# A transformer layer on eight cores: LN1, V and first Q/K in slots of one tile, the first expert's weights requested earlier, LN2 items skewed between the engines

### What is the reference?

```python
# x: (8, 2048, 1024); c: (8, 1024); heads 16 x 64; experts 8, hidden 4096, top 2
mod = (silu(c) @ wmod).reshape(8, 6, 1, -1)          # sa, ca, ga, sb, cb, gb
ga = (2 * (ga >= 0) - 1) * max(abs(ga), 0.25)        # gb likewise
h = layernorm(x) * (1 + ca) + sa
# attention: a second layer norm with gamma, beta; qkv; causal softmax; W_o
xn = layernorm(h) * ln_gamma + ln_beta
Q, K, V = split((xn @ W_qkv.T).reshape(b, t, 16, 192))
x = x + ga * (softmax(causal(Q @ K.T / 8)) @ V @ W_o.T)
h = layernorm(x) * (1 + cb) + sb
# mixture of experts: gates from h, the expert's input is layernorm(h)
top_vals, top_idx = top_k(h @ Wg, 2);  gate = softmax(top_vals) * alpha[top_idx]
y = sum over the two experts e of
      gate_e * (gelu((layernorm(h) * ln_w[e] + ln_b[e]) @ fc1[e] + fc1_b[e]) @ fc2[e] + fc2_b[e])
x = x + gb * y
```

### Which lines change?

The front is one loop of 32 slots on each engine: in slot s, VectorE makes statistics of tile s and applies LN1 to tile s-2; ScalarE squares s-2, normalises s-4 (rsqrt for pairs of tiles) and copies V of s-11; TensorE transposes a group in two halves, makes V of tile s-10, and one Q or K product. `hn` has eight buffers instead of four, `xr` six instead of eight. GpSimd clears the Q/K buffers before it requests W_v and W_qk. In the `l2` items t and h are made for i-2 (was i-1), the copy for i-3 (was i-2), the normalisation and logits for i-4 (was i-2 and i-3), with six buffers of h2 and one of t2. A1 to A4 of the first expert are requested at the step behind the last product with V, C1 at item 19. In the expert loop token rows and tables are gathered two tiles ahead, and the requests stand in other places of the slot.

```diff
-            for it in range(6):
-                if it < 4:
-                    stats(it)
...
-                g = it - 1
-                if 0 <= g < 4:
-                    apply(g)
+            for s in range(FRONT):
+                g, r = divmod(s - 8, 4)
+                if 0 <= g < 4 and r < 2:
+                    d2 = 2 * r + 1
...
+                if s < NQT:
+                    stats(s)
+                    done = v_st.now()
+                j = s - 2
+                if 0 <= j < NQT:
...
+                    e.scalar_tensor_tensor(tf[j % 2][:], xr[j % 6][:], mvx[:, 2 * j:2 * j + 1],
+                                           ca_r[:], ALU.subtract, ALU.mult).then_inc(*v_t1.up(j))
+                if s < NQT:
+                    e.wait_ge(*done)
+                    aggr(s)
+                if 0 <= j < NQT:
+                    e.wait_ge(*v_t1.at(j))
+                    e.wait_ge(*a_rs.at(("1", j // 2)))
+                    if j >= 4:
+                        e.wait_ge(*a_hn.at(j - 4))
+                    e.scalar_tensor_tensor(h1[j % 4][:], tf[j % 2][:], rs1[:, j:j + 1], sa_r[:],
...
+                t = s - 10
+                if 0 <= t < NQT:
+                    g = t // 4
+                    if t % 4 == 0:
+                        e.wait_ge(*a_hx.at((g, 2)))
+                        e.wait_ge(*v_hx.at((g, 3)))
...
+                    if t >= 2:
+                        e.wait_ge(*a_v.at(t - 2))
...
+                g, r = divmod(s - 12, 4)
+                if 0 <= g < 4 and r < 2:
+                    qkv(0, r, g, 2 * g + r)
...
-                    if i < NQT:
-                        e.wait_ge(*v_st.at(("y", i)))
+                    j = i - 1
+                    if 0 <= j < NQT:
+                        e.wait_ge(*v_st.at(("y", j)))
...
-                    j = i - 1
+                    j = i - 3
                     if 0 <= j < NQT:
                         e.wait_ge(*v_h.at(("2", j)))
...
+                    j = i - 4
+                    if 0 <= j < NQT:
+                        e.wait_ge(*g_sm.at(("v2", j)))
+                        e.wait_ge(*a_rs.now())
+                        rsq(rs2[:, j:j + 1], e2[:, j:j + 1], ("4", j))
...
-                    j = i - 1
+                    j = i - 2
                     if 0 <= j < NQT:
                         e.wait_ge(*a_rs.at(("3", j)))
...
-                    j = f["i"] - 2
+                    j = f["i"] - 3
...
-                    j = f["i"] - 3
+                    j = f["i"] - 4
...
-                    if f["i"] == FIRST_LATE:
-                        e.wait_ge(*t_av.at(("end", 8 * NP - 1)))
-                        for x in PRELOAD:
-                            if x == "C1":
-                                e.wait_ge(*a_sq.at(("2", NQT - 1)))
-                            e.dma_start(wsl[PLACE[x]][:], tabs[x][0:128]).then_inc(
-                                *s_w[x].up("pre", 16))
+                    if f["i"] == NQT + 3:
+                        e.dma_start(wsl[PLACE["C1"]][:], tabs["C1"][0:128]).then_inc(
+                            *s_w["C1"].up("pre", 16))
+                elif kind == "pre":
+                    e.wait_ge(*t_av.at(("end", 8 * NP - 1)))
+                    for x in PRELOAD[:4]:
+                        e.dma_start(wsl[PLACE[x]][:], tabs[x][0:128]).then_inc(
+                            *s_w[x].up("pre", 16))
...
-                if 1 <= s - LAG["C2"] < NU:
-                    load_bias("C", s - LAG["C2"])
-                if 1 <= s - LAG["D2"] < NU:
-                    load_bias("D", s - LAG["D2"])
-                if s + 1 < NU and s >= 1:
-                    gather(s + 1)
                 for x in SLOT_ORDER:
...
+                    if x == "D2" and s + 2 < NU:
+                        gather_tab(s + 2)
+                    if x == "A2" and s + 2 < NU:
+                        gather_rows(s + 2)
...
+                    if x == "A3" and 1 <= s + 1 - LAG["D2"] < NU:
+                        load_bias("D", s + 1 - LAG["D2"])
+                    if x == "A4" and 1 <= s + 1 - LAG["C2"] < NU:
+                        load_bias("C", s + 1 - LAG["C2"])
```

More of the change, by code:

```diff
@@ L14 @@
 T = 2048
+FRONT = 32
 D = 1024
@@ L184, in attention_steps @@
             i = f["i"]
-            if 0 <= i - 2 < NQT:
+            if 0 <= i - 3 < NQT:
                 f["ct"] = ci
                 ci += 1
-            if 0 <= i - 3 < NQT:
+            if 0 <= i - 4 < NQT:
                 f["cl"] = ci
@@ L281, in build_nc @@
         h1 = [at("h1%d" % i, (128, D), BF16, (112 + 2 * i) * kb) for i in range(4)]
-        hn = [at("hn%d" % i, (128, D), BF16, (120 + 2 * i) * kb) for i in range(4)]
+        hn = [at("hn%d" % i, (128, D), BF16, (120 + 2 * i if i < 4 else 144 + 2 * i) * kb) for i in range(8)]
         wst = [at("wst%d" % i, (128, ND * D), BF16, (40 + 16 * i) * kb) for i in range(2)]
         wst2 = at("wst2", (128, ND * D), BF16, 144 * kb)
-        xr = [at("xr%d" % i, (128, D), F32, (128 + 4 * i) * kb) for i in range(8)]
+        xr = [at("xr%d" % i, (128, D), F32, (128 + 4 * i) * kb) for i in range(6)]
         ctx_all = at("ctx", (128, NP * T), BF16, 128 * kb)
@@ L299, in build_nc @@
         x2 = [at("x2%d" % i, (128, D), F32, (12 + 4 * i) * kb) for i in range(3)]
-        t2 = [at("t2%d" % i, (128, D), F32, (24 + 4 * i) * kb) for i in range(2)]
-        h2 = [at("h2%d" % i, (128, D), BF16, (32 + 2 * i) * kb) for i in range(4)]
+        t2 = at("t2", (128, D), F32, 24 * kb)
+        h2 = [at("h2%d" % i, (128, D), BF16, (28 + 2 * i) * kb) for i in range(6)]
         hT = [at("hT%d" % i, (128, D), BF16, (188 + 2 * i) * kb) for i in range(2)]
@@ L399, in build_nc @@
         s_wqk = [sig("s_wqk%d" % i) for i in range(4)]
-        s_xr = [sig("s_xr%d" % i) for i in range(8)]
+        s_xr = [sig("s_xr%d" % i) for i in range(6)]
         s_mr = [sig("s_mr%d" % i) for i in range(4)]
@@ L504, in tensor @@
             e.wait_ge(*s_const.at("all"))
-            for it in range(6):
-                g = it - 2
-                if 0 <= g < 4:
[L508 to L524, removed]
-                g = it - 1
-                if 0 <= g < 4:
-                    e.wait_ge(*a_hn.at(4 * g + 3))
-                    for d2 in range(4):
+            for s in range(FRONT):
+                g, r = divmod(s - 8, 4)
+                if 0 <= g < 4 and r < 2:
+                    if r == 0:
+                        e.wait_ge(*a_hn.at(4 * g + 3))
+                    for d2 in (2 * r, 2 * r + 1):
                         if d2 >= 2 or g >= 1:
@@ L537, in tensor @@
                                 ins = e.transpose(bank[:, o:o + 128],
-                                                  hn[j][:, dc * 128:(dc + 1) * 128], ident[:])
+                                                  hn[(4 * g + j) % 8][:, dc * 128:(dc + 1) * 128],
+                                                  ident[:])
                         ins.then_inc(*t_tr.up((g, d2)))
+                t = s - 10
[4 more added lines that the diff above has]
+                        e.wait_ge(*v_hx.at((g, 3)))
+                    if t == 0:
+                        e.wait_ge(*s_wv.at("all"))
+                        e.wait_ge(*a_mod.at(SA))
+                    if t >= 2:
+                        e.wait_ge(*a_v.at(t - 2))
+                    for dc in range(ND):
+                        for half in range(2):
+                            ins = mm(SREG[t % 2][:, half * 512:half * 512 + 512],
+                                     hc(dc)[:, t * 128:(t + 1) * 128],
+                                     wv_sb[:, dc * D + half * 512:dc * D + half * 512 + 512],
+                                     dc == 0, dc == ND - 1)
+                    ins.then_inc(*t_v.up(t))
+                g, r = divmod(s - 12, 4)
+                if 0 <= g < 4 and r < 2:
+                    qkv(0, r, g, 2 * g + r)
             for kind, f in STEPS:
@@ L766, in chain @@
                 e.wait_ge(*s.now())
[L768 to L800, removed]
@@ L802, in vector, with stats @@
-            for it in range(6):
-                if it < 4:
-                    stats(it)
[L805 to L818, removed]
-                    apply(g)
+            def stats(t):
+                e.wait_ge(*s_xr[t % 6].at(t))
+                for half in range(2):
+                    e.bn_stats(bstx[t][:, 6 * half:6 * half + 6],
+                               xr[t % 6][:, 512 * half:512 * half + 512]).then_inc(*v_st.up())
@@ new lines, in aggr @@
+            def aggr(t):
+                e.bn_aggr(mvx[:, 2 * t:2 * t + 2], bstx[t][:]).then_inc(*v_st.up(("x", t)))
+            for s in range(FRONT):
+                g, r = divmod(s - 8, 4)
+                if 0 <= g < 4 and r < 2:
+                    d2 = 2 * r + 1
+                    if g == 0:
+                        e.wait_ge(*s_gb.at("all"))
+                    e.wait_ge(*t_tr.at((g, d2)))
+                    bank = OB[1].bitcast(BF16)
+                    for k in range(2):
```

(152 more changed lines are left out.)

7 lines of the change are left out of this document (3 added, 4 removed).

### Where does the old version spend its time?

The page is one execution under the profiler, slowest core; times in us unless marked ns, Lnnn a source line. Parts: engine busy times, 40 slices in busy tenths (PEclk is TensorE's granted clock), DMA queues, the critical chain, the costliest instruction groups (busy, mean ns, idle before and its releaser), DMA issues.

```text
span 2422.9 us, 46088 instructions; the slowest of 8 cores (2329.5 to 2422.9 us)
## 1 busy us (share of the span) xinstructions
PE 1933.8 (80%) x16856; PEld 1189.9 (49%) x16856; DVE 816.7 (34%) x1604; ACT 906.5 (37%) x2027; POOL 747.4 (31%) x811
## 2 busy tenths in 40 slices
PE   2367898999999654512899999999998999999996
PEld 0122344444444322212776666666666666666663
DVE  1632777777777642430111111111111111111111
ACT  1443466767677434400433222222222222222220
POOL 5000131111111100111344444444444444444444
PEclk8687899999999877755999999999999999999998
DMA  9304112200000221298449978789989978766222
GB/s 180 86 0 70 25 21 45 45 1 10 10 10 11 86 83 70 87 169 145 77 81 154 161 137 151 128 165 151 164 149 159 165 133 153 118 99 110 29 23 35
DMA packets 92313, 223.93 MB, mean 92 GB/s; under 512 B 56336, under 2 KB 57088, under 8 KB 82880
## 3 DMA queue, kind: packets, MB, share of 16 engines
q0 software_dynamic: 71808, 191.39, 47.0%
q1 hardware_dynamic: 20288, 29.59, 3.9%
HBM read 1420.45 MB, written 33.03 MB: 600 GB/s over the span
## 4 chain that ended last, share of the span: by engine, by line
PE 70%; issue 9%; DVE 8%; DMA 5%; ACT 4%; another core or an unknown queue 2%; POOL 1%; DVEq 0%; ACTq 0%; SPq 0%; POOLq 0%
PE psS L480 36%; PE psP L480 18%; PE psO L480 15%; DMA wsl<-wt_A,idx_ws 3%; DVE pm L834 3%; DMA xg<-xn_d,idx_g 1%; DMA xr<-x_tok 1%; DVE bst L878 1%; DVE t L887 1%; PE psS L712 1%; ACT pt L1141 1%; ACT hn L1110 1%; DVE h L795 1%; ACT hT L1185 1%
## 5 line engine op out<-in xcount | busy, mean ns | idle before, releaser
L480 PE MATMUL psS<-xgT,wsl 128*128 128x128 bf16 x9984 | 613.0, 221 | 127.6 <-issue 77.2
L1218 ACT ACTIVATE a_A<-psS,stab 128x128 bf16<-128x128 f32 x1248 | 353.6, 371 | 906.4 <-PE psS L480 616.6
L480 PEld LDWEIGHTS psS<-xgT,wsl 128*128 128x128 bf16 x9984 | 581.5, 99 | 180.5 <-issue 147.5
L834 DVE TENSOR_REDUCE pm<-psP 128x1 f32<-128x512 f32 (+3 forms) x640 | 378.3, 608 | 166.1 <-PE psP L480 158.1
L1141 ACT ACTIVATE pt<-psS 128x1024 bf16<-128x1024 f32 (+1 forms) x320 | 282.5, 894 | 97.8 <-PE psS L480 93.0
L480 PE MATMUL psP<-wsl,a_A 128*128 128x512 bf16 x1248 | 307.2, 404 | 3.7 <-DMA wsl<-wt_D,idx_ws 3.3
L1340 POOL DMA_INDIRECT wsl<-wt_A,idx_ws x156 | 156.7, 1005 | 420.3 <-PE psS L480 395.3
L480 PE MATMUL psO<-wsl,a_A 128*128 128x512 bf16 x1248 | 282.0, 379 | 1.8 <-ACT a_A L1218 1.8
L480 PE MATMUL psP<-kk,qq 128*128 128x512 bf16 (+3 forms) x640 | 219.3, 360 | 62.5 <-DVE pm L834 32.1
L480 PE MATMUL psS<-qq,kk 128*128 128x512 bf16 (+3 forms) x640 | 185.1, 360 | 42.0 <-ACT pt L1141 37.5
L480 PEld LDWEIGHTS psP<-wsl,a_A 128*128 128x128 bf16 x1248 | 126.3, 104 | 154.4 <-issue 38.9
(11 more groups left out here) (185 smaller groups left out, 1652.2 us busy)
## 6 DMA issues: line engine op xcount, KB each, us to landing
wst<-wmodR POOLq DMA_DIRECT2D x6, 2048.0 KB, 14.7
xr<-x_tok SPq DMA_DIRECT2D x16, 512.0 KB, 6.0
x_in<-x_tok SPq DMA_DIRECT2D x16, 512.0 KB, 3.3
out<-x SPq DMA_DIRECT2D x32, 256.0 KB, 2.4
wsl<-wt_A POOLq DMA_DIRECT2D x4, 2048.0 KB
wqk<-wqkT POOLq DMA_DIRECT2D x16, 256.0 KB, 4.6
qq<-mrs SPq DMA_DIRECT2D x256, 0.2 KB, 1.7
xn_d<-xn SPq DMA_DIRECT2D x16, 256.0 KB, 2.0
```

What stands on the lines that cost most here:

```text
L480: return e.matmul(o, lhsT, rhs, start=start, stop=stop, skip_group_check=True)
L834: e.reduce_max(pm[b % 2][:, col:col + 1], PA[ci % 2][:, 0:n], axis=AX).then_inc(*v_pa.up(ci))
L1218: e.activation(dst[:, k * 128:(k + 1) * 128], FB[nf % 3][:, fl * 128:(fl + 1) * 128], AFT.Gelu_apprx_tanh, bias=stab[u % 6][:, bc:bc + 1]) ...
```

### What were the times without the change?

| | |
|---|---|
| median of 3 runs | 2414.13 us (2403.93 to 2451.12) |
| profiled execution | 2424.5 us, slowest core's span 2422.9 us |
| cores 0 to 3, median span | 2336.3 us, clock 0.913 |
| cores 4 to 7, median span | 2406.0 us, clock 0.913 |
| busy over the span | PE 1933.8, DVE 816.7, ACT 906.5, POOL 747.4 us |
| last V and Q/K products of the front end | about 226 us |
| GpSimd issues four loads of A1 to A4 ahead of the routing | from 1030.31 us |
| GpSimd issues the first token gather | 1068.00 us |

### Faster or slower?

The kernel now needs 6.8% less time.

The changed kernel takes 2243.85 us (median of 4 runs, 2238.92 to 2259.31) against 2414.13 us: faster; the ratio of the undisturbed executions is 0.9325 (95% interval 0.924 to 0.941).

A forecast was written before the change was run, and what follows sets the result against it. The expert loop, half of the span, was taken as bound by TensorE. From 2414 us, -20 (front), -50 (LN2), -28 (start of the experts) and +4 (shared DMA) gave 2320, stated as 2322 us for weight waits; range 2270 to 2372 us.

The forecast's parts named there:

- The front: Stretch up to the last V products: slots of about 6.5 us let engines overlap, ending near 204 instead of 226 us, -20 us.
- The expert loop: Half of the span, behind the three touched stretches: bound by TensorE, its reordered requests expected to change little.
- weight waits: Slowest core's expert loop: may give some time back waiting for weights, so 2322 us was said instead of 2320.
- The skew of the LN2 items: LN2 items: removes ScalarE's waits for VectorE's statistics and h; 3.2 of 7.3 us credited over sixteen items, -50 us.
- The early weight requests: Start of the experts: four of five loads requested at the end of attention, -28 us, with +4 us for shared DMA engines.
- The gather's wait: Start of the experts: the token gather's 32.2 us wait behind the first weights nearly goes.
- the second tile's wait: Start of the experts: 34.2 us for weights behind three more loads; stays, but earlier.
- sharing the DMA engines: End of attention: early loads share DMA engines with the last LN2 tiles' input and stores, +4 us.

### Why was the prediction too small?

**The expert loop: the step that failed.** The forecast held that the reordered requests of the expert loop would change little, since TensorE bounds it; its sum has nothing for them but 2 us lost in weight waits. On the cores that set the time they were worth the most of all parts: the loop of core 5 fell from 1319 to 1232 us. The main cause is GpSimd's order of requests: before, a weight load, two bias loads, a table gather, a row gather and another weight load followed each other every 1.27 us, and TensorE paused for 2.2 us in each slot inside its matmul groups, 77.2 us in all on core 5, and not at all on cores 0 to 3. With the old order put back in the changed kernel it took 2326 us instead of 2244, and the pauses were 73.6 us; with only the new order in the kernel before it took 2336 us instead of 2405 to 2409, and they were 3.6 us; with the same requests in a row but two tiles ahead it took 2323 to 2328 us with 76.0 us of pauses on the slowest core. In each of these comparisons GpSimd's requests in the expert loop are all that differs. The profile of the kernel before had shown it: 77.2 us idle put down to issue in front of the expert matmuls, and a die median of 2406.0 us beside one of 2336.3 us. The forecast took the loop's length as one floor for all cores. Without this part the other stretches sum to -103 us on core 5, close to the -94 us of the forecast, and that is luck: the front and the LN2 items gave some 50 us more than forecast, and the stretch behind attention took about as much back.

**Why a row of requests stops TensorE is not settled.** The pauses lie where nothing is waited for. The packets of TensorE's instruction queue, 16,384 bytes each, took 1.06 us on average in the loops of core 5 before and after alike, so the fetches themselves were not longer. There were 98 of them in the last 1232 us of core 5 before, one in about 12.6 us, so they are too few to be behind each of the three to five pauses that lie within 4 us of each other; whether one was asked for late can't be read. The Trainium skill, "Runtime: NRT & Kernel Launch", Instruction fetch mechanics, says that an engine's instructions stream in blocks of 16 KiB over its own DMA queue, mostly hidden; the packet size agrees. The traces show no cause for the difference between the dies; on a second chip it was the other four cores that were long before (2363.8 to 2411.1 against 2329.2 to 2338.0 us). Nor is it shown whether the number of requests in the row, their kinds or their place in the slot does it: the new order still has rows of up to four.

**The front: right mechanism, too small.** Forecast were 20 us, by a slot of 6.5 us behind a first V product near 100 us. Measured were 46: first V product at 88.2 us on core 5, sixteen tiles in 89 us, 5.5 us each. So about 12 of the missing us lay in the start and 15 in the slot (the forecast's end was 204 us, the measured one 177). The mean V matmul was 396 ns instead of 437, at a granted clock of 0.83 between 60 and 177 us where it had been 0.76 between 60 and 223 (full speed, 1.0, being 2.4 GHz; the trace shows only this and 0.5): TensorE waited less and was granted more. No run changed the front alone; one comparison bears on it. The kernel with the front and the new order of requests, but without the skew and the early weight requests, ended at a median of 2285 us on cores without pauses, the kernel before with the new order alone at 2327 us on another chip: 42 us.

**The skew of the LN2 items: right mechanism, sized too low, and its end missed.** Forecast were 50 us over sixteen items, on the ground that VectorE's 5.3 us an item and its bank would keep more than half of ScalarE's wait. Twelve items inside attention alone gave 75 us, 186 to 111, 6.2 us each, as ScalarE's waits for the statistics and for h fell from 107.8 to 9.5 us. The longer skew cost 7 us behind the last exponential (47 to 54 us, seen where the first loads were requested late). With the skew alone added, on cores without pauses, 2285 us became 2213 us.

**The early weight requests: forecast as a gain of 24 us, in the stretches a loss.** The gather's wait did vanish (36 to 8 us, the 28 us of the forecast), and the second tile's wait of about 35 us stayed, as forecast. But sharing the DMA engines was put at 4 us and cost about 42: the stretch from the last exponential to the last logits took 96 us, against 54 us with all five loads requested behind the last store of x. A tile's x needs the buffer whose store is still on its way; that store took 44.1 us instead of 2.4, as its queue got 207 packets with 0.39 MB in 20 us while the loads' queue got 207 with 3.13 MB. The Trainium skill, "DMA: Bandwidth & Descriptors", Queues, rings and completion order, says that each DMA engine goes round the queues packet by packet; the equal packet counts agree, and so does the cost: small packets wait for large ones. With all five loads behind the last store of x, the first expert product began at 991.5 instead of 1000.3 us on core 5. Whether the kernel's time would follow is open: that version took 2248.7 us on another chip, where its slowest cores still had 15.6 and 27.6 us of pauses; its cores without pauses ended at a median of 2213 us. With the four early loads requested at item 16, behind the last W_o product and between the two places, they held up the routing instead (70 us for 34) and the time stayed at 2242.9 us.

### What carries over to other kernels?

Look at the spans of all cores before taking an engine's busy share for a floor: where one die is 70 us longer with the same clock and the same work, the line of the waits that says "issue" has a price, and here it was the spacing of GpSimd's indirect requests. Keep indirect requests apart, each behind a weight load of its own place in the slot, rather than in a row at the slot's start. Before requesting megabytes early, list which small stores the next tiles or the routing wait for: here the wait moved with the request, from the tiles' x to the routing to the first gather. Behind those stores is the place that the stretches favour here, by 9 us at the first expert product; that it shortens the kernel was not shown.

### What did the runs show of the hardware?

Six indirect requests in a row, 1.27 us apart, went with pauses, most of them under 1.5 us, in TensorE's matmul stream on four cores of the chip only, cores 4 to 7 on one chip (46 to 77 us per core) and, by the spans, cores 0 to 3 on another. Spacing them left 0 to 11.4 us per core in the changed kernel's profile. On the other chip it left 5.8 to 27.6 us on cores 1 to 3 in the version with the first loads requested last, and 9.6 to 51.1 us on cores 0 to 3 in the version with the LN2 items of before; cores 4 to 7 had 0.2 us at most in both. So the spacing lessens them and is no cure everywhere.

A store of 256 KB landed in 2.4 us on free DMA engines and in 44.1 us behind loads of 8 MB in another queue.
